# The last thirteen own-row scalings of five softmax layers on another engine, with new instruction orders

**Profile.** How to read it: one execution, slowest core, us unless ns; L and a number is a source line. 1 busy time by engine, 2 the same in 40 slices (tenths; PEclk the granted TensorE clock), 3 DMA queues, 4 the chain that set the end, 5 groups by cost and what they waited for, 6 DMA issues and landing times. The chain is left out here.

```text
span 4517.9 us, 90945 instructions
## 1 busy us (share of the span) xinstructions
PE 3713.5 (82%) x28779; PEld 3013.3 (67%) x28779; DVE 3504.0 (78%) x10891; ACT 2774.0 (61%) x6709; POOL 2564.7 (57%) x2460
## 2 busy tenths in 40 slices
PE   4999999999997998897897787588677567588886
PEld 3989988898895665565465454477566455477776
DVE  6988888888895554786786689577688688688887
ACT  2766666666674664687577589777434233276776
POOL 3777777777200002773773656077676477367764
PEclk9999999999999999998998889699899688688998
DMA  3554477777543333564344245333466244312221
GB/s 99 165 153 164 159 232 247 234 251 246 192 153 105 111 108 93 145 170 133 82 134 125 78 134 147 95 94 98 109 165 168 82 124 129 87 54 66 66 62 47
DMA packets 669815, 599.40 MB, mean 133 GB/s; under 512 B 75978, under 2 KB 531101, under 8 KB 669284
## 3 DMA queue, kind: packets, MB, share of 16 engines
q1 hardware_dynamic: 586228, 442.35, 31.1%
q0 software_dynamic: 83184, 152.34, 13.0%
HBM read 262.59 MB, written 334.60 MB: 132 GB/s over the span
## 5 line engine op out<-in xcount | busy, mean ns | idle before, releaser
L1101 POOL DMA_INDIRECT work<-table,grow x1176 | 1307.1, 1111 | 1362.4 <-SPq L429 918.4
L439 PE MATMUL bank<-ident,work 128*128 128x128 f32 x6664 | 1021.0, 289 | 297.8 <-DMA work<-table,grow 80.2
L439 PEld LDWEIGHTS bank<-ident,work 128*128 128x128 f32 x6664 | 802.6, 149 | 435.2 <-issue 131.8
L963 ACT ACTIVATE work<-bank 128x512 f32<-128x512 f32 x882 | 516.0, 596 | 313.3 <-PE bank L450 195.7
L444 PEld LDWEIGHTS bank<-ident,work 128*128 128x128 f32 x2548 | 331.4, 156 | 286.7 <-issue 242.7
L450 PE MATMUL bank<-gS,work 128*128 128x128 f32 x3528 | 502.3, 287 | 12.1 <-ACT work L1604 6.1
L444 PE MATMUL bank<-ident,work 128*128 128x128 f32 x2548 | 397.4, 301 | 122.2 <-issue 99.8
L450 PEld LDWEIGHTS bank<-gS,work 128*128 128x128 f32 x3528 | 446.2, 198 | 61.9 <-issue 36.0
L845 POOL DMA_INDIRECT work<-in_x,work x392 | 381.7, 974 | 122.3 <-issue 111.2
L1112 DVE TENSOR_TENSOR_SCAN work<-same,work 128x512 f32<-128x512 uint8 x343 | 433.7, 1264 | 5.3 <-SPq L429 4.1
L1628 DVE TENSOR_TENSOR_SCAN work<-same,work,bank 128x512 f32<-128x512 uint8 x258 | 328.6, 1274 | 89.8 <-PE bank L444 48.7
(11 more groups left out here) (317 smaller groups left out, 7810.7 us busy)
## 6 DMA issues: line engine op xcount, KB each, us to landing
table<-work SPq DMA_DIRECT2D x931, 256.0 KB, 2.3
work<-table SPq DMA_DIRECT2D x245, 256.0 KB
work<-own SPq DMA_DIRECT2D x147, 256.0 KB, 2.9
work<-in_x SPq DMA_DIRECT2D x98, 256.0 KB, 3.7
out<-work SPq DMA_DIRECT2D x98, 256.0 KB
own<-work SPq DMA_DIRECT2D x98, 256.0 KB
work<-table,grow POOLq DMA_INDIRECT x1176
staged<-work POOLq DMA_DIRECT2D x49, 256.0 KB
```

Of the source, the lines that this page charges most:

```text
L439: ins = nc.tensor.transpose(dst[:, j * P:(j + 1) * P], src[:, j * P:(j + 1) * P], ident[:, :])
L963: ins = nc.scalar.activation(d[buf][l], bank[l][:, :], ACT.Copy)
L1101: pool.indirect_dma_start(rows(into)[:, j, :], None, table[number][0:TAB + EP if layer == "heads" else TAB, :], bass.IndirectOffsetOnAxis( ...
```

**Timings so far.**

| what | value |
|---|---|
| median of 3 executions | 4514.4 us (4511.78 to 4515.8) |
| profiled execution: its own time, its span | 4519.67 us, 4517.9 us |
| TensorE matmul busy | 3713.5 us (82%) |
| VectorE busy | 3504.0 us (78%) |
| ScalarE busy | 2774.0 us (61%) |
| GpSimd busy | 2564.7 us (57%) |
| own rows scaled on ScalarE, 588 pieces of 128x128 | 186.4 us |
| own rows scaled on VectorE, 98 of 128x512 | 66.9 us |

**Computes.**

```python
# block two, one layer (three of them)
h = leaky_relu(xs[src] + xd[dst], 0.2);  e = h @ att[l]
m = segment_max(e, dst, N);  a = exp(e - m[dst]);  s = segment_sum(a, dst, N)
alpha = a / (s[dst] + 1e-16)
out = segment_sum(alpha[:, None] * xs[src], dst, N) + bias[l]     # src, dst include i -> i
x = relu(out)
# block four, one layer (three of them; H = 4 heads)
e = leaky_relu(a_src[src] + a_dst[dst], 0.2)
alpha = exp(e - m[dst]) / s[dst]
out = segment_sum(xp[src] * alpha[:, :, None], dst, n) + bias;  h = relu(out)
```

**Patch.** For the last 13 chunks of each of the five layers the step `mh` is replaced by `mt`, with a semaphore of its own; the multiply is the same. In `gat2` layers `mt` is one VectorE multiply of 128x512 with a broadcast weight operand, in `gat4` layers one GpSimd multiply with the four-head broadcast that VectorE had. The tail has 13 chunks in all five layers (it had 9, 4, 2, 9 and 9), and nearly all offsets of their steps are new. The semaphores of the stores are counted in one ring instead of two.

```diff
+class Share:
+    def __init__(self, sem, spans):
+        self.sem, self.spans = sem, spans
+    def done(self, layer, i):
+        count = 0
+        for one, span in self.spans.items():
+            count += max(min(i + 1, span.stop) - span.start, 0) if one == layer else len(span)
+            if one == layer:
+                break
+        return count
...
     "gat2_1": (64, 388,
...
-        "ld:sp:-209 mh:act:-17 mg:act:-30 ct:pe:3 cs:dve:56 rl:act:97 rw:pe:128 ps:dve:172 re:act:152 st:sp:11",
-        4, 74,
-        "ld:sp:-248 mh:act:42 mg:act:-17 ct:pe:87 cs:dve:-13 rl:act:195 rw:pe:248 ps:dve:98 re:act:325 st:sp:44"),
+        "ld:sp:-202 mh:act:7 mg:act:-37 ct:pe:3 cs:dve:59 rl:act:105 rw:pe:125 ps:dve:129 re:act:166 st:sp:-3",
+        13, 68,
+        "ld:sp:-213 mt:dve:3 mg:act:-7 ct:pe:40 cs:dve:106 rl:act:123 rw:pe:122 ps:dve:190 re:act:134 st:sp:51"),
...
     "gat4_1": (60, 314,
...
-        9, 88,
-        "ld:sp:-282 mh:dve:-35 mg:dve:-59 ct:pe:36 cs:dve:93 rl:act:445 rw:pe:206 ps:dve:282 re:act:401 st:sp:6"),
+        13, 60,
+        "ld:sp:-180 mt:pool:9 mg:dve:-7 ct:pe:43 cs:dve:69 rl:act:134 rw:pe:144 ps:dve:207 re:act:115 st:sp:30"),
...
+TAIL = {layer: order[5] for layer, order in ORDER.items()}
...
+        S["mh"] = Share(sem("mh"), {layer: range(0, ECH - TAIL[layer]) for layer in OWN_ROWS})
+        S["mt"] = Share(sem("mt"), {layer: range(ECH - TAIL[layer], ECH) for layer in OWN_ROWS})
+
+        def own_rows_scaled(pe, layer, i):
+            step = S["mt" if i >= ECH - TAIL[layer] else "mh"]
+            pe.wait_ge(step.sem, step.done(layer, i))
...
                 elif name == "ct":
                     pe.wait_ge(S["mg"].sem, S["mg"].done(layer, i))
-                    pe.wait_ge(S["mh"].sem, S["mh"].done(layer, i))
+                    own_rows_scaled(pe, layer, i)
...
+                elif name == "mt":
+                    chain_wait(dve, layer, turn_of(layer, i)[0], "fo")
+                    dve.wait_ge(loaded_own.sem(layer, i), loaded_own.landed(layer, i))
+                    q, place = turn_of(layer, i)
+                    b, w = rows(buf(layer, "H", i)), asc_[q % 2][:, place:P:32]
+                    v.tensor_tensor(b, b, w.unsqueeze(2).to_broadcast([P, TILES, P]), ALU.mult).then_inc(S["mt"].sem, 1)
...
         def gat4_pool(pool, layer):
             def step(name, i):
+                if name == "mt":
+                    chain_wait(pool, layer, turn_of(layer, i)[0], "fo")
+                    pool.wait_ge(loaded_own.sem(layer, i), loaded_own.landed(layer, i))
+                    b = buf(layer, "H", i)
+                    nc.gpsimd.tensor_tensor(by_head(b), by_head(b), weight_heads(asc_, layer, i), ALU.mult).then_inc(S["mt"].sem, 1)
+                    return
```

More of the change, by code:

```diff
@@ L200 @@
     "gat2_0": (64, 352,
[L201 to L207, removed]
@@ L208 @@
-    "gat2_1": (64, 388,
-        "ga:pool:-99 sp:dve:-182 sf:pe:26 eb:act:78 lb:dve:141 pr:pe:116 ea:act:143 la:dve:162 sc:pe:170",
-        "ev:act:167 m1:dve:203 mrow:pe:188 m2:dve:225 mcol:pe:216 m3:dve:241 ex:act:239 s1:dve:276 srow:pe:275 "
-        "s2:dve:300 scol:pe:300 s3:dve:313 fin:pe:330 fo:act:351",
-        "ld:sp:-209 mh:act:-17 mg:act:-30 ct:pe:3 cs:dve:56 rl:act:97 rw:pe:128 ps:dve:172 re:act:152 st:sp:11",
-        4, 74,
-        "ld:sp:-248 mh:act:42 mg:act:-17 ct:pe:87 cs:dve:-13 rl:act:195 rw:pe:248 ps:dve:98 re:act:325 st:sp:44"),
@@ L215 @@
-    "gat2_2": (84, 352,
[L216 to L223, removed]
+        "ga:pool:148 sp:dve:-63 sf:pe:24 eb:act:93 lb:dve:98 pr:pe:64 ea:act:122 la:dve:107 sc:pe:126 ot:pe:42 "
@@ new lines @@
+        "oe:act:94 os:sp:-19",
+        "ev:act:180 m1:dve:155 mrow:pe:137 m2:dve:163 mcol:pe:153 m3:dve:190 ex:act:232 s1:dve:230 srow:pe:230 "
+        "s2:dve:249 scol:pe:249 s3:dve:268 fin:pe:301 fo:act:352",
+        "ld:sp:-163 mh:act:6 mg:act:20 ct:pe:0 cs:dve:43 rl:act:109 rw:pe:86 ps:dve:110 re:act:170 st:sp:76",
+        13, 54,
+        "ld:sp:-139 mt:dve:-3 mg:act:12 ct:pe:20 cs:dve:59 rl:act:104 rw:pe:105 ps:dve:151 re:act:153 st:sp:23"),
+    "gat2_1": (64, 388,
+        "ga:pool:-80 sp:dve:-258 sf:pe:40 eb:act:80 lb:dve:150 pr:pe:115 ea:act:145 la:dve:163 sc:pe:176",
+        "ev:act:175 m1:dve:202 mrow:pe:188 m2:dve:217 mcol:pe:199 m3:dve:250 ex:act:242 s1:dve:273 srow:pe:284 "
+        "s2:dve:288 scol:pe:297 s3:dve:317 fin:pe:338 fo:act:346",
+        "ld:sp:-202 mh:act:7 mg:act:-37 ct:pe:3 cs:dve:59 rl:act:105 rw:pe:125 ps:dve:129 re:act:166 st:sp:-3",
+        13, 68,
+        "ld:sp:-213 mt:dve:3 mg:act:-7 ct:pe:40 cs:dve:106 rl:act:123 rw:pe:122 ps:dve:190 re:act:134 st:sp:51"),
@@ new lines @@
+    "gat2_2": (84, 352,
+        "ga:pool:254 sp:dve:-47 sf:pe:1 eb:act:34 lb:dve:58 pr:pe:37 ea:act:86 la:dve:114 sc:pe:131",
+        "ev:act:136 m1:dve:128 mrow:pe:160 m2:dve:162 mcol:pe:203 m3:dve:193 ex:act:228 s1:dve:222 srow:pe:266 "
+        "s2:dve:244 scol:pe:287 s3:dve:271 fin:pe:294 fo:act:295",
+        "ld:sp:-90 mh:act:-39 mg:act:-34 ct:pe:14 cs:dve:12 rl:act:32 lr:sp:-45 rt:pe:41 y:dve:56 bs:dve:72 bv:dve:79 "
+        "sd:act:97 rs:dve:103 no:act:135 st:sp:171 xt:pe:188 xe:act:194",
+        13, 96,
+        "ld:sp:-151 mt:dve:-4 mg:act:-58 ct:pe:56 cs:dve:80 rl:act:97 lr:sp:19 rt:pe:99 y:dve:124 bs:dve:159 bv:dve:177 "
+        "sd:act:213 rs:dve:192 no:act:243 st:sp:261 xt:pe:285 xe:act:309"),
@@ L232 @@
     "gat4_0": (54, 338,
[L233 to L238, removed]
-    "gat4_1": (60, 314,
[L240 to L243, removed]
-        9, 88,
-        "ld:sp:-282 mh:dve:-35 mg:dve:-59 ct:pe:36 cs:dve:93 rl:act:445 rw:pe:206 ps:dve:282 re:act:401 st:sp:6"),
+        "ga:pool:-182 sp:dve:-172 pr:pe:118 ea:act:138 sc:pe:132 ot:pe:-19 oe:act:43 os:sp:19",
+        "ev:act:154 m1:dve:160 mrow:pe:171 m2:dve:177 mcol:pe:176 m3:dve:194 ex:act:216 s1:dve:213 srow:pe:238 "
+        "s2:dve:233 scol:pe:245 s3:dve:248 fin:pe:282 fo:act:331",
+        "ld:sp:-156 mh:dve:-43 mg:dve:-42 ct:pe:-33 cs:dve:-1 rl:act:69 rw:pe:63 ps:dve:74 re:act:102 st:sp:8",
+        13, 40,
+        "ld:sp:-85 mt:pool:25 mg:dve:6 ct:pe:32 cs:dve:63 rl:act:132 rw:pe:110 ps:dve:123 re:act:171 st:sp:65"),
+    "gat4_1": (60, 314,
+        "ga:pool:8 sp:dve:-397 pr:pe:27 ea:act:28 sc:pe:36",
+        "ev:act:85 m1:dve:68 mrow:pe:101 m2:dve:117 mcol:pe:113 m3:dve:140 ex:act:162 s1:dve:190 srow:pe:207 s2:dve:219 "
+        "scol:pe:252 s3:dve:244 fin:pe:281 fo:act:308",
+        "ld:sp:-255 mh:dve:-27 mg:dve:-11 ct:pe:13 cs:dve:18 rl:act:85 rw:pe:64 ps:dve:112 re:act:113 st:sp:-45",
+        13, 60,
+        "ld:sp:-180 mt:pool:9 mg:dve:-7 ct:pe:43 cs:dve:69 rl:act:134 rw:pe:144 ps:dve:207 re:act:115 st:sp:30"),
     "heads": (116, 345,
@@ L371, in build @@
                 ("sp", LAYERS[1:], ECH), ("pr ea sc", SOFT, ECH), ("sf eb la lb", GAT2, ECH),
-                ("mg", GAT2 + ["mean"] + GAT4, ECH), ("mh", GAT2 + GAT4, ECH), ("ct cs", GAT2 + ["mean"] + GAT4, ECH),
+                ("mg", GAT2 + ["mean"] + GAT4, ECH), ("ct cs", GAT2 + ["mean"] + GAT4, ECH),
                 ("rl", GAT2 + GAT4, ECH), ("ps", ["gat2_0", "gat2_1"] + GAT4, ECH),
@@ L380, in build @@
                 S[nm] = Stage(sem(nm), layers, per)
+        OWN_ROWS = GAT2 + GAT4
+        S["mh"] = Share(sem("mh"), {layer: range(0, ECH - TAIL[layer]) for layer in OWN_ROWS})
[3 more added lines that the diff above has]
+            pe.wait_ge(step.sem, step.done(layer, i))
         CV, CT, CA = sem("chain_vector"), sem("chain_tensor"), sem("chain_scalar")
@@ L394, in ring_of @@
         def ring_of(name, kind, layers, dmas):
-            size = {layer: COUNT[layer]["H" if kind == "O" and "O" not in COUNT[layer] else kind] for layer in layers}
+            size = {layer: COUNT[layer][kind] for layer in layers}
             return Ring(lane_sems(name, max(size.values())), list(layers), size, dmas)
@@ L402, in build @@
         loaded_ew = ring_of("loaded_ew", "W", ["first"], 1)
-        stored = ring_of("stored", "O", ["first", "gat2_0", "gat2_1", "mean"] + GAT4, 1)
-        stored_x4 = ring_of("stored_x4", "X", ["gat2_2"], 1)
+        out_of = dict(first="O", gat2_0="H", gat2_1="H", gat2_2="X", mean="O", gat4_0="H", gat4_1="H")
+        stored = Ring(lane_sems("stored", 4), list(out_of), {layer: COUNT[layer][kind] for layer, kind in out_of.items()}, 1)
         stored_own = ring_of("stored_own", "N", ["gat2_0", "gat4_0"], 1)
@@ L1087, in store_rows @@
             settle(sp, s_sync)
-            sp.dma_start(slot_rows(table[TARGET[layer]], chunk_at(layer, i), TAB if layer == "gat4_1" else NP), rows(buf(layer, "O" if "O" in BUFS[layer] else "H", i)))\
+            sp.dma_start(slot_rows(table[TARGET[layer]], chunk_at(layer, i), TAB if layer == "gat4_1" else NP), rows(buf(layer, out_of[layer], i)))\
               .then_inc(stored.sem(layer, i), 16)
@@ L1492, in step @@
                 elif name == "lr":
```

(10 more changed lines are left out.)

**After the run.** New time over old: 0.9932, so faster.

The changed kernel takes 4486.0 us (median of 6, 4481.8 to 4493.2) against 4515.2 us of the kernel before in the same rounds (4511.8 to 4537.0): a ratio of 0.9932, interval 0.9916 to 0.9948, or 23 to 38 us less. The profiled spans are 4517.9 and 4483.3 us. The spans differ by 34.6 us where the medians differ by 29.2, so by my estimate sums of such times are good to some 5 to 10 us.

The account below looks back on a forecast made before the run. The prediction took the five layer ends to count one for one, ScalarE pacing gat2_2's: 12 us there, 5 each in gat2_0 and gat2_1, 2 each in gat4_0 and gat4_1; 4514.4 - 26 = 4488 us, range 4466 to 4507.

Parts of the forecast that it names:

- the whole gain of 26 us: Ends of all five layers, after the last gathers: shorter ends shorten the kernel one for one, together 26 us.
- ScalarE sets the pace in gat2_2's end, and the move takes 1.18 us a chunk off it: End of gat2_2: ScalarE is busiest; moving 13 multiplies to VectorE saves at most 15 us, 12 expected.
- That VectorE would become nearly as full: End of gat2_2: VectorE takes about 0.69 us a chunk, so 12 us are expected of at most 15.
- The new orders of the earlier chunks I count as nothing: Chunks ahead of the ends, all layers: their new orders were counted as no gain.
- gat2_0 and gat2_1 give 5 us each at their ends: Ends of gat2_0 and gat2_1: at most 15 us each from the move, 5 each expected.
- the ring of four buffers: Ends of gat2_0 and gat2_1: load, scale, copy, store, load soon sets the pace, leaving 5 us each.
- GpSimd's multiply gives 2 us in each gat4 layer: Ends of gat4_0 and gat4_1: at most 9 us each off VectorE, 2 each expected, held by ring and slower GpSimd.
- The way to the other side: Ring-bound ends, GpSimd multiply of 2 us or more, VectorE load waits, slower steady stretches: 4525 us; chance of slower 0.08.
- the 14 us forecast for four ends: Ends other than gat2_2's: 5 us each in gat2_0 and gat2_1, 2 each in gat4_0 and gat4_1.

**Why the prediction had the total right and its parts wrong.**

The forecast was 4488 us with a range of 4466 to 4507; measured were 4486.0 us, ratio 0.9932. But the forecast put the whole gain of 26 us into the ends of five layers, the stretches in which the last chunks are combined. ScalarE evicts the weights from PSUM once for each of a layer's seven groups of chunks, and every moved multiply comes after the sixth of these evictions. Cut there, the five ends give 11.8 us in the profiles and the stretches ahead of them 20.5 us. Of the sum, 30.2 us are one layer's.

**The main cause is one layer, the third attention layer (gat2_2), and it has two halves.** With only that layer changed the kernel took 4498.1 us against 4527.1 us of the kernel before on the same chip, ratio 0.9943, out of 0.9932 for the whole change; the layer went from 442.7 to 412.6 us. 14.3 us of that lie ahead of the first moved multiply and come with the new order, the rest is in the end, 100.1 to 84.3 us, where the move and the new order each relieve ScalarE.

**"ScalarE sets the pace in gat2_2's end, and the move takes 1.18 us a chunk off it": the engine was right, the gain was mis-sized low for what else the end got.** 12 us were forecast and the end fell by 15.8 us (by 13.6 in another profile with the same instructions there). The move alone, on the old orders, took 11.2 us off it (to 88.9 us). The new orders alone, with the multiply still on ScalarE, took 8.9 us off it (to 91.2 us), which the forecast had at nothing. Both together give 84.3 us. From the first to the last scaling of the gathered rows in the last group of eight chunks the four kernels take 43.9 us (before), 34.0 (move alone), 36.1 (orders alone) and 32.8 (both). The two gains do not add. In the old order ScalarE stood 1.20 us a chunk for a transpose. The new order fills that wait, and ScalarE, back to back, then takes 5.15 us a chunk. With the multiply moved as well VectorE becomes the fuller engine (70.4 of 84 us, ScalarE 65.6), and ScalarE waits for its scan, 7.7 us in the whole end. That VectorE would become nearly as full was forecast. The row it was read from, 2825 to 2885 us, is not the layer's last 60 us as was said there: the layer ends at 2921.7 us, and in its true last 60 us ScalarE is busy 48.0 and VectorE 31.6 us.

**"The new orders of the earlier chunks I count as nothing": this step failed.** The forecast gave no reason for that nothing. With the orders new and the multiply on its old engine, the kernel took 0.9970 of the time before (0.9956 to 0.9984), 6 to 20 us less. Ahead of the sixth eviction of the weights, where no multiply has moved, gat2_2 took 328 to 330 us in four profiles with the new order and 341 to 349 in three with the old, gat4_0 269 to 272 against 279 to 293, and gat4_1 282 to 285 against 290 to 295. In gat4_0 one wait goes with it: VectorE waited 14 to 18 us for the load of own rows in three groups of chunks under the old order, and 1 to 2 us under the new one. The new order issues that load 22 units earlier relative to the combine steps (offset -156 for -134, where a chunk's period is 54) and the gathers 269 units earlier; neither shift was tried alone. In gat2_2 VectorE is the busiest engine in that stretch, and what it waits for most is ScalarE's eviction in the score steps. Its waits before and after (total us, times, longest us):

```profile
DVE work L1649 <- ACT work L1585: 24.3, 7, 7.1
DVE work L1679 <- ACT work L1609: 14.0, 5, 6.8
```

It was 22 to 24 us in the three profiles with the old order and 14 us in all four with the new, so 8 to 10 of the 14 us go with this wait. Which of the new offsets shortens it was not tried. ScalarE's idle time ahead of the sixth eviction fell from 84.6 to 75.9 us and its busy time from 258.4 to 253.1 us with the same 679 instructions, and the granted clock of TensorE rose from 0.88 to 0.93:

```profile
2479.00:2822.00 343.00, 264.93 (x1814) 160.72 (x1814) 284.27 (x762) 258.38 (x679) 213.42 (x195) 0.88 0.44 121
```
```profile
2486.00:2815.00 329.00, 258.87 (x1804) 150.54 (x1804) 282.08 (x762) 253.12 (x679) 204.58 (x196) 0.93 0.45 126
```

These are the busy times of PE, weight load, VectorE, ScalarE and GpSimd in that stretch, first before, then after; the next number is the granted clock. Whether the higher clock is a cause or a result of the shorter stretch is not shown. Most of ScalarE's lower busy time is one overlap: after the 128x4 square root, 0.29 us long, the next instruction starts after 0.19 us in all 35 chunks, where before it started after 0.36 us or later in nearly all of them, with the two evictions behind it exchanged. Why it started later is not shown.

**"gat2_0 and gat2_1 give 5 us each at their ends": not seen against the kernel before.** Their ends went from 65.0 to 65.8 and from 64.0 to 62.1 us. Relieving ScalarE did work there: with the new orders and the multiply on ScalarE they took 68.5 and 68.9 us, so the move is worth 3 and 7 us in the new orders (4 and 6 by a second profile with it), which is close to the spread of single profiles. But those orders without the move are 3.5 and 4.9 us longer there than the old ones, and the two cancel. The forecast's reason for a small figure was that the ring of four buffers (load, scale, copy, store, load) soon sets the pace, and the rows bear it out. VectorE, which now does the multiply, waits 9.5 us for loads in the last 38 us of gat2_1, up to 3.2 us at once, and in the same 38 us SyncE waits 17.2 us for stores to land before it can issue the next load into their buffer. The wait changed engines and did not go.

**"GpSimd's multiply gives 2 us in each gat4 layer": not seen.** With these multiplies on VectorE again, and all else as changed, the kernel took 0.9925 of the time before, against 0.9932, which is no difference. GpSimd needs 1.078 us for one and VectorE 0.672, and while GpSimd works VectorE's own two-operand steps get longer (below), which eats 3 of the 9 us taken off it. What is left goes into waits: in the 70 us of gat4_0's end VectorE waits 17.3 us for TensorE, and GpSimd, whose scaled rows TensorE needs, waits 40.6 us for the loads.

**The way to the other side, a slower kernel at 4525 us, was right in some parts.** The rings do set the pace of the four ends, and VectorE does wait for loads in the gat2 layers. But GpSimd's multiply takes 1.08 us and not 2. And the new orders, which were to lose a few us in the steady stretches, won 20.5 in the profiles; only gat2_0 clearly lost (1 to 11 us). The multiplies on VectorE and GpSimd with the orders left as they were did make the kernel slower, by 0.33%, and the new tails with the moved multiplies on the old orders by 0.68%. So the total came out near by luck: about 20 us that were not counted stood in for the 14 us forecast for four ends that gave nothing (together they took 4.0 us more). Why the new tails lose that much on the old orders is open: in that run gat2_1's and gat4_0's ends were 5 to 6 us longer and several stretches ahead of the sixth eviction 3 to 7 us, within which the spread from one execution to the next (4 us in gat4_1's end, 10 us in gat2_0, and 14 us in gat4_0 ahead of its sixth eviction, 279.1 and 292.8 us on the same old order) hides the parts. The two slower kernels also have the new counting of the stores, which the kernel before has not, and no run has it alone. With it and only gat2_2 changed the kernel was 0.57% faster (0.39 to 0.75), and that layer's own gain, 30 us, is 0.66%. So by the medians the counting costs next to nothing, but up to some 12 us (an estimate from this interval) is not excluded.

**What to carry to other kernels.**

When a diff moves a step to another engine and also reorders, cut the layer at a point that all moved steps follow and price both sides: here the side that no moved step touches gave more than the one it was about. Moving work off the busiest engine pays where that engine is without waits for transfers (gat2_2's end, 11 us on the old order and 5 to 7 us on the new) and hardly where a ring of buffers makes it wait (the other four), since the wait goes along to the engine that takes the step. An engine's fixed order has to be made for the new placement: the move changed the time by -0.38% in the new orders and, with the new counting of the stores, by +0.33% in the old. Try a new order without the move too, since it can be worth as much. One profile of a stretch is not enough for a few us, because the same instructions ahead of gat2_0's sixth eviction took 295.7, 302.3 and 305.3 us in three executions.

**What the runs showed of the hardware that was not expected.**

GpSimd's multiply stretches VectorE's steps that read two tensors from SBUF. Groups of VectorE in gat4_0's end (line, shape, count, busy us, mean ns, idle us), the changed kernel with the multiplies on GpSimd:

```profile
L1657 DVE SCALAR_TENSOR_TENSOR work<-same,work 128x512 f32<-128x512 uint8 x14 | 11.0, 784 | 0.6 <-ACT work L1857 0.6
L1884 DVE TENSOR_TENSOR work<-work,alc 128x512 f32<-128x512 f32 x13 | 10.5, 807 | 2.6 <-ACT sp_col L1409 2.6
```

and the same steps with the multiplies on VectorE, all else equal:

```profile
L1595 DVE SCALAR_TENSOR_TENSOR work<-same,work 128x512 f32<-128x512 uint8 x15 | 10.2, 681 | 1.3 <-ACT work L1795 1.3
L1822 DVE TENSOR_TENSOR work<-work,alc 128x512 f32<-128x512 f32 x13 | 8.9, 683 | 0.0
```

784 against 681 ns and 807 against 683 ns, over 27 steps about 3 us; the scan, which reads one of its tensors from PSUM, stays at 1275 to 1277 ns. A single case takes 1.39 us in place of 0.67 while GpSimd multiplies from 3495.81 on:

```profile
3495.81 1.07 POOL L1792 TENSOR_TENSOR work<-work,asc 128x512 f32<-128x512 f32 x1 [2.27 <-DMA work<-table]
3496.04 1.39 DVE L1657 SCALAR_TENSOR_TENSOR work<-same,work 128x512 f32<-128x512 uint8 x1
```

The Trainium skill (SBUF — State Buffer, Who interferes with whom) says that a VectorE instruction with two SBUF inputs contends with a GpSimd instruction that reads SBUF; the rows agree, with 0.72 us lost in this one.

The four-head multiply on GpSimd takes 1078 ns against 672 ns on VectorE, 1.6 times as long. The Trainium skill (GPSIMD Engine Reference, Elementwise — side-by-side cycle accounting) has 1.96 times for an fp32 add of 2048 elements; here, for a multiply of 512, the ratio is smaller.
